# A five-stage model on one core: cumulative sums for the decay of the first attention, another order at its end, and bf16 products that nobody reads

## The diff under test

In the first attention the log-decays are summed once for all heads by a triangle that holds each image apart: once as heads x tokens (`cum_t`, a high and a low part, with 38 + 3 rows of mask values below), once as tokens x heads (`cum`). The exponent of a tile is then one product per head, which selects the head's two rows and the mask, and ACT's exponential adds the other sum as its bias, one instruction for each group of tokens. The weighted values move between q and k, the gate's halves between the scores. The group norm's moments are 16 x 2 numbers instead of 128 x 16, and two small products widen the factors. The last chunk is squared and summed by halves from PSUM, its root is made by ACT (ln, exp), and the last output product goes by halves. DoRA's norm moves into the second layer, and the splits of weight pieces 12 to 14 move behind the attention. `keep_busy(n)` issues n products of bf16 tiles of 128 x 512 into a PSUM tile that is overwritten later: 8 at the start, 9, 8, 15 and 9 behind the four norms, 23 and 7 in the routing.

```diff
+            def keep_busy(count, tile=None, numbers=None):
+                left, right = numbers or (constb("ident"), constb("select")[:, 0:512])
+                for _ in range(count):
+                    mm((acc[0][0] if tile is None else tile)[:, :], left, right, start=True, stop=True)
...
+            keep_busy(8, numbers=from_set)
...
             norm(0)
+            keep_busy(9, numbers=from_cst)
...
+                if c == 0:
+                    pe.wait_ge(la_done, 1)
+                    upto = const("neg_upto")
+                    for hf in range(2):
+                        p = open_tile("cum_t", hf)
+                        for gi, (t0, r) in enumerate(GRP):
+                            if t0 // HT == hf:
+                                o = t0 - hf * HT
+                                last = mm(p[0:64, o:o + r], la_twice[0:r, gi, :], upto[0:r, 0:r], start=True, stop=True)
...
                     for i in range(3):
                         r = GMAX if i < 2 else 76
-                        neg = constb("causal_t" if i < 2 else "causal_t2")
-                        pe.wait_ge(steps_done, 3 * c + i + 1)
                         p = open_tile("decay", c, i)
-                        for x in range(2):
-                            mm(p[0:r, 0:4 * r], after[0:r, 0:r], steps[x][i][0:r, 0:4 * r],
-                               start=(x == 0), stop=False)
-                        mm(p[0:r, 0:4 * r], constb("ident")[0:r, 0:r], neg[0:r, :],
-                           start=False, stop=True).then_inc(tiles_filled, 1)
...
+                        for hd in (2 * c + i,) if i < 2 else (2 * c, 2 * c + 1):
+                            sel = head_sel[hd // 8][:, hd % 8, 0:r]
...
+                            last = mm(out.rearrange("p (f t) -> p f t", f=2), sel, tok, start=True, stop=True)
...
+            weighted0(C0 - 1)
+            wo(C0 - 3, ((0, 0), (0, 1)))
+            group_sums(C0 - 1)
+            widened(C0 - 2)
+            wo(C0 - 3, ((1, 0), (1, 1))).then_inc(wo_mms, 1)
+            widened(C0 - 1)
...
+            wo(C0 - 2).then_inc(wo_mms, 1)
+            for hf in range(2):
+                wo(C0 - 1, ((0, hf), (1, hf)), ready=hf).then_inc(wo_mms, 1)
             norm(1)
-            pe.wait_ge(dora_sq, 4)
-            p = open_tile("fro")
-            mm(p[:, 0:4], const("ones"), fro[:, 0:4], start=True, stop=True).then_inc(tiles_filled, 1)
+            keep_busy(8)
...
             norm(2)
+            keep_busy(15)
...
             norm(3)
+            keep_busy(9)
...
+            keep_busy(23)
             pe.wait_ge(rank_done, 1)
...
+            keep_busy(7)
             pe.wait_ge(pick_done, 1)
... ScalarE
-                        A(decay[i][0:r, :], bank("decay", c, i)[0:r, 0:4 * r], ACT.Exp).then_inc(act_evac, 1)
...
+                        for x in range(4):
+                            gi, hd = (x, 2 * c + i) if i < 2 else (4 + x % 2, 2 * c + x // 2)
+                            last = A(decay[i][0:r, x * r:(x + 1) * r], bank("decay", c, i)[0:r, x * r:(x + 1) * r],
+                                     ACT.Exp, bias=cum[0:r, gi, hd:hd + 1])
...
+            A(gstd[0:16, :], gvar[0:16, :], ACT.Ln).then_inc(act_step, 1)
...
+            A(gstd[0:16, :], gstd[0:16, :], ACT.Exp, scale=-0.5).then_inc(last_rstd_done, 1)
... GpSimd
-            def decay_steps(c):
...
-                            last = G.tensor_tensor(out, take, upto, ALU.mult)
...
-                    settle(G.tensor_tensor(gstd, gvar, minus_half[:, :], ALU.pow))
-                    settle(G.tensor_scalar(gscale[l % 2], gstd, col("gn_w", l), 0.5, ALU.mult, ALU.mult))
...
+                    settle(G.tensor_tensor(gstd[0:16, :], gvar[0:16, :], minus_half[0:16, :], ALU.pow))
+                    widen(l)
```

More of the change, by code:

```diff
@@ L59 @@
 NVEC = 32
[L61 to L68, removed]
+FOLD = 64 + S + 3
+CST = dict(ident=(0, 128), mean=(128, 128), ones=(256, 128), neg_upto=(384, 128), head_sel=(512, H0),
+           gn_head=(528, 2), pos_of=(530, S), image_of=(568, 6 * B), iota=(664, CAP), desc=(673, E0),
+           position=(681, S))
+NCST = 719
+CSB = dict(ident=(0, 128), unseen_at=(128, GMAX), unseen=(242, 2 * GMAX + 76), causal=(546, 4 * GMAX),
+           causal2=(1002, 4 * 76), same_pos=(1306, 512), other_image=(1818, 128), select=(1946, 4096))
+NCSB = 6042
 def psum_order():
@@ L86, in psum_order @@
     add("dve", "la")
-    for c in range(C0 + 1):
+    for c in range(C0):
         if c < C0:
@@ L91, in psum_order @@
                     add("dve", "v0", c // 4, gi)
[L92 to L97, removed]
+            for hf in halves:
+                add("dve", "q0", c, hf)
+        if 1 <= c <= C0:
             for hf in halves:
@@ L100, in psum_order @@
         if c < C0:
-            for i in range(4):
-                add("dve", "score0", c, i)
             for hf in halves:
+                add("dve", "k0", c, hf)
+        if c == 0:
+            for hf in halves:
+                add("dve", "cum_t", hf)
+            add("dve", "cum")
+        if c >= 2:
+            add("dve", "gn_wide", c - 2)
+        if c < C0:
+            for i in range(3):
+                add("act", "decay", c, i)
+            for hf in halves:
+                for i in range(2):
+                    add("dve", "score0", c, 2 * hf + i)
                 add("act", "g0", c, hf)
-        if c >= 1:
+        if 1 <= c <= C0:
             add("dve", "gn", c - 1)
+    for hf in halves:
+        add("act", "pv0", C0 - 1, hf)
+    add("dve", "gn", C0 - 1)
+    add("dve", "gn_wide", C0 - 2)
+    add("dve", "gn_wide", C0 - 1)
     for w in range(2):
@@ L143, in psum_order @@
                 value(E0 * (c + 1) + e + 2)
+            if c == 0 and e == 5:
+                add("dve", "fro")
             if c < C1 - 1 and e == 6:
@@ L320, in build @@
         gsq = cut(T)
+        gated = lambda l: osb[l % 2] if l < C0 - 1 else q0[0]
         def by_group(piece):
             return (piece[:, 0:4 * GMAX], piece[:, 4 * GMAX:8 * GMAX], piece[:, 8 * GMAX:8 * GMAX + 4 * 76])
-        steps = [by_group(a[:, 2 * T:2 * T + 1216]) for a in (act_hi, act_lo)]
+        head_sel = [a[0:FOLD, 2 * T:2 * T + 8 * GMAX].rearrange("p (h j) -> p h j", h=8) for a in (act_hi, act_lo)]
         decay = by_group(cut(1216))
@@ L696, in wo, with weighted0, group_sums, widened @@
                                      (slice(None), slice(o + hf * HT, o + (hf + 1) * HT)), c == 0, c == C0 - 1)
-                last.then_inc(wo_mms, 1)
-            for c in range(C0 + 3):
+                return last
+            def weighted0(l):
+                pe.wait_ge(dve_evac, evacuated("v0", l // 4, 5))
+                pe.wait_ge(dve_evac, evacuated("score0", l, 3))
+                for hf in range(2):
+                    p = open_tile("pv0", l, hf)
+                    for par in range(2):
+                        for gi, (t0, r) in enumerate(GRP):
+                            if t0 // HT == hf:
+                                big = gi < 4
+                                a = att[par] if big else att[2]
+                                o = (gi if big else 2 * par + gi - 4) * r
+                                hd = 128 * (l % 4) + 64 * par
+                                last = mm(p[64 * par:64 * par + 64, t0 - hf * HT:t0 - hf * HT + r],
+                                          v0[l // 4][0:r, gi, hd:hd + 64], a[0:r, o:o + r],
+                                          start=True, stop=True)
+                    last.then_inc(tiles_filled, 1)
+            def group_sums(l):
+                pe.wait_ge(gsq_read, l + 1)
+                p = open_tile("gn", l)
+                for x in range(2):
+                    last = mm(p[0:16, 2 * x:2 * x + 2], gsum[:, 16 * x:16 * x + 16], const("gn_head"),
+                              start=True, stop=True)
+                last.then_inc(tiles_filled, 1)
+            def widened(l):
+                pe.wait_ge(gwide_done, l + 1)
+                p = open_tile("gn_wide", l)
+                for x in range(2):
+                    last = mm(p[:, 16 * x:16 * x + 16], gwide[0:16, x].rearrange("p h n -> p (h n)"), ident[0:16, 0:16],
+                              start=True, stop=True)
+                last.then_inc(tiles_filled, 1)
+            for c in range(C0):
                 if c < C0:
@@ L735, in _ @@
-                if c >= 3:
[L736 to L754, removed]
+                        for hd in (2 * c + i,) if i < 2 else (2 * c, 2 * c + 1):
+                            sel = head_sel[hd // 8][:, hd % 8, 0:r]
+                            if i < 2:
+                                out, tok = p[0:r, 0:4 * r], halves_t[:, :, 0:2 * GMAX]
+                            else:
+                                out, tok = p[0:r, 152 * (hd % 2):152 * (hd % 2) + 152], halves_t[:, :, 2 * GMAX:HT]
+                            last = mm(out.rearrange("p (f t) -> p f t", f=2), sel, tok, start=True, stop=True)
@@ L755, in _ @@
```

(127 more changed lines are left out.)

247 lines of the change are left out of this document (148 added, 99 removed).

## What the kernel has to compute

```python
def _L0_attn_ref(x, Wq, Wk, Wv, Wg, Wa, ba, Wo, gn_w, gn_b):   # 16 heads of 64
    q = silu(x @ Wq); k = silu(x @ Wk); v = x @ Wv
    log_alpha = -softplus(x @ Wa + ba)
    cum = cumsum(log_alpha, axis=1).transpose(0, 2, 1)
    diff = cum[:, :, :, None] - cum[:, :, None, :]
    decay = exp(where(causal, diff, -inf))
    attn = einsum('bhid,bhjd->bhij', q, k) * decay
    o = einsum('bhij,bhjd->bhid', attn, v)
    # group norm: mean and variance over (tokens, 64) of each image and head
    o = (o - mean) / sqrt(var + 1e-5) * gn_w + gn_b
    return (o * sigmoid(x @ Wg)) @ Wo
```

## The kernel as it stood

| | |
|---|---|
| time, median of 3 runs | 484.13 us (482.47 to 484.39) |
| the profiled execution | 485.03 us, span 483.2 us |
| granted PE clock, mean | 0.923 of full |
| PE busy | 414.3 us (86%) |
| DVE busy | 288.3 us (60%) |
| ACT busy | 173.0 us (36%) |
| POOL busy | 137.4 us (28%) |
| idle of PE before the last products with Wo (waits for the low parts) | 10.7 us, 3 times |
| longest idle of PE in the routing of the last layer | 6.1 us |

### Its profile

How to read it: one execution, slowest core, us unless ns; L and a number is a source line. 1 busy time by engine, 2 the same in 40 slices (tenths; PEclk the granted TensorE clock), 3 DMA queues, 4 the chain that set the end, 5 groups by cost and what they waited for, 6 DMA issues and landing times.

```text
span 483.2 us, 8610 instructions
## 1 busy us (share of the span) xinstructions
PE 414.3 (86%) x3401; PEld 371.5 (77%) x3401; DVE 288.3 (60%) x547; ACT 173.0 (36%) x361; POOL 137.4 (28%) x151
## 2 busy tenths in 40 slices
PE   6989988989787558999999998999797977579997
PEld 4668877778776446698998998998784664479997
DVE  0484456766585546765896787787754786640111
ACT  1354544145354237453135134225113334103231
POOL 0249898778896732110000000000000120010000
PEclk9979999999899669679999999999898989759997
DMA  8732210100121110163334355273000000004811
GB/s 307 275 88 85 98 45 1 43 1 23 43 68 43 45 43 0 45 194 102 113 105 135 96 166 163 71 239 103 0 1 1 3 4 1 1 0 133 266 39 52
DMA packets 15399, 39.16 MB, mean 81 GB/s; under 512 B 2744, under 2 KB 4280, under 8 KB 15232
## 3 DMA queue, kind: packets, MB, share of 16 engines
q1 hardware_dynamic: 13776, 37.11, 24.2%
q10 hardware_dynamic: 1584, 1.50, 0.9%
HBM read 37.83 MB, written 0.78 MB: 80 GB/s over the span
## 4 chain that ended last, share of the span: by engine, by line
PE 57%; DVE 21%; POOL 10%; issue 8%; ACT 3%; DMA 1%; DVEq 0%; ACTq 0%; POOLq 0%
PE ring L654 7%; PE ring L655 6%; PE ring L656 6%; POOL act_hl L1895 4%; PE ring L1068 3%; PE ring L1057 3%; PE ring L645 3%; PE acc L654 3%; POOL region_x L1924 3%; PE acc L656 3%; PE acc L655 3%; DVE act_hl L1642 3%; PE ring L634 2%; DVE region_x L1517 2%; DVE region_x L1613 2%
## 5 line engine op out<-in xcount | busy, mean ns | idle before, releaser
L654 PE MATMUL ring<-hn_hi,w_hi 128*128 128x304 f32 x256 | 83.2, 325 | 12.7 <-DVE region_x L1510 7.4
L655 PE MATMUL ring<-hn_lo,w_hi 128*128 128x304 f32 x256 | 79.5, 311 | 0.0
L656 PE MATMUL ring<-hn_hi,w_lo 128*128 128x304 f32 x256 | 79.3, 310 | 0.0
L654 PE MATMUL acc<-act_hl,w_hi 128*128 128x304 f32 x160 | 51.8, 324 | 13.3 <-DVE act_hl L1534 10.7
L654 PEld LDWEIGHTS ring<-hn_hi,w_hi 128*128 128x128 f32 x256 | 50.3, 197 | 16.8 <-DVE region_x L1510 8.6
L1943 POOL TENSOR_TENSOR region_x<-region_x 128x320 f32<-128x320 f32 x8 | 5.8, 724 | 180.3 <-DVE region_x L1725 180.3
L655 PE MATMUL acc<-act_hl,w_hi 128*128 128x304 f32 x160 | 50.7, 317 | 0.0
L656 PE MATMUL acc<-act_hl,w_lo 128*128 128x304 f32 x160 | 50.5, 316 | 0.0
L655 PEld LDWEIGHTS ring<-hn_lo,w_hi 128*128 128x128 f32 x256 | 50.3, 196 | 0.1
L656 PEld LDWEIGHTS ring<-hn_hi,w_lo 128*128 128x128 f32 x256 | 50.3, 196 | 0.0
L1881 POOL TENSOR_TENSOR w_lo<-raw,w_hi 128x1024 fp32r<-128x1024 f32 (+1 forms) x16 | 36.5, 2291 | 37.7 <-ACT w_hi L1158 37.6
(11 more groups left out here) (217 smaller groups left out, 823.2 us busy)
## 6 DMA issues: line engine op xcount, KB each, us to landing
raw<-in_pieces SPq DMA_DIRECT2D x26, 512.0 KB, 3.9
region_x<-onehot_rows SPq DMA_DIRECT2D x56, 152.0 KB, 3.6
region_x<-in_mlp SPq DMA_DIRECT2D x9, 512.0 KB, 4.9
raw<-in_mlp SPq DMA_DIRECT2D x7, 512.0 KB, 4.0
region_x<-in_patches SPq DMA_DIRECT2D x6, 288.0 KB, 5.1
csb<-in_csb SPq DMA_DIRECT2D x1, 1596.0 KB, 14.4
raw<-in_pieces SPq DMA_DIRECT2D x4, 256.0 KB, 2.9
region_x<-in_wlin ACTq DMA_DIRECT2D x6, 128.0 KB, 5.3
```

The source lines that it names most:

```text
L654: mm(out, w[0][cols_w], x[0][cols_x], start=start, stop=False)
L655: mm(out, w[0][cols_w], x[1][cols_x], start=False, stop=False)
L656: return mm(out, w[1][cols_w], x[0][cols_x], start=False, stop=stop)
```

## Expected

POOL (GpSimd) was taken to bind the first attention's loop. From 484 us, 17 (loop), 7.5 (end) and 9 (unread products) were taken off, giving 450.5; with new waits 452 us, range 443 to 465.

## On the chip

Faster: a run takes 4.9% less time than it did.

| | before | after |
|---|---|---|
| median | 484.19 us (482.47 to 484.39, 4 runs) | 461.13 us (458.14 to 462.19, 4 runs) |
| ratio | | 0.9506, 95% interval 0.9481 to 0.9531 |
| profiled execution, its span | 485.03, 483.2 us | 458.14, 456.3 us |
| granted clock, mean | 0.923 | 0.957 |

The kernel is 23.1 us faster; 32 were forecast, and the time lies inside the range. The profiled execution is the fastest of the four: the others took 460.3 to 462.2 us, at mean clocks of 0.959, 0.945 and 0.945. The profiled execution of the kernel before, at 485.03 us, was a little slower than its four runs. So stage times read from the two traces add up to 27 us, not to 23, and this has to be kept in mind.

What follows compares the result with a forecast made beforehand.

Steps and rivals of the forecast that it cites:

- GpSimd binds the loop, not TensorE: First attention's loop: POOL, busy 13.93 of 15 us beside PE's 11.41, binds; it falls to some 8 us a chunk.
- The rival, fewer products on TensorE: First attention's loop: PE as binder instead of POOL; the prediction rejects this and gives it no chance of its own.
- The loop saves 17 us: First attention's loop: 113 us become 96, from about 87 us of work at PE's pitch plus some waits on DVE.
- The end saves 7.5 us: Weighted values' end to last output product: 19.5 us become 12, without the 3.4 us power, with halved sums and DVE's shift.
- The unread products bring 9 us: Higher clock gives about 5 us from 197 to 212 us, and 4 behind patch product, third norm and in the routing.
- The 23 products in the routing would fit 4.9 of 6.1 us, and overrun at half clock: Routing: at an estimated 0.21 us each, the unread products fill 4.9 of 6.1 us of waiting, and overrun at half clock.
- The slow side of the forecast: ACT and DVE on the path for 3 us a chunk, unread products overrunning by 10 us: 489 us; chance of slower 0.02.

## Looking back

### Why the prediction was right or wrong

The main cause of the measured 23.1 us is that GpSimd no longer holds up the loop of the first attention. With its operand steps left out in seven of eight chunks, and all products of TensorE kept, the old kernel took 474.0 us instead of 484.9: 11.0 us, beside 15.0 for the whole rewritten attention. The unread products are the other 8.8 us: without them the new kernel took 470.0 us instead of 461.1. The time forecast, 452 us, was 9 us too low.

**GpSimd binds the loop, not TensorE: right.** Before, it was busy 13.93 of 15 us and TensorE 11.41; after, 6.30 and 14.94. The rival, fewer products on TensorE, was tried alone: with one product instead of three for each tile the old kernel took 487.1 us, not less than 484.9. The path was not quite the one forecast, which had TensorE's gaps end on GpSimd's steps and weight splits. In the old trace no gap ended on the steps. TensorE waited 5.0 us for the weights' low parts, which GpSimd makes in order behind the steps, and 7.4 us for score tiles that VectorE had to empty; VectorE in turn idled 9.6 us for the group norm's scale, which came from GpSimd. With the steps left out the waits for low parts were gone, 6.5 us of those for score tiles remained, and VectorE still waited 8.1 us in the loop for the scale. In all TensorE's idle time in the loop fell from 16.0 to 8.8 us; the other 3.7 of the 10.9 us that the loop gained are busy time, at a granted clock of 1.00 instead of 0.97. That run also made VectorE's instructions shorter (last section), which was not separated.

What gave the rest of the 15.0 us was not run alone. In the loop 3.4 us are left (105.0 us with the steps out, 101.6 in the new kernel without unread products). The old kernel with the steps out and one product a tile ran its loop in 99.8 us with the long power still in it, so fewer products are enough to explain them. The shorter power (0.79 us instead of 3.44) stands in the chain behind the loop; its own worth is not shown.

**The loop saves 17 us: the size came by luck.** In the profiled execution the loop fell from 115.9 to 98.6 us, by 17.3. But the forecast of 96 us was 87 us of TensorE's work and about 9 us of waits (for a stretch that it put at 113 us before), and the trace has 98 us of work and 0.6 us of waits. The work was too low because the time between two matmuls of 304 columns, 0.127 us, was read from a stretch of 10 us with 79 matmuls of which 15 are shorter; where such matmuls follow one another at full clock they start 0.139 us apart, which over the 324 of the loop is 4 us (an estimate); where the rest of the missing work lies is left open. The waits were too high because VectorE was busy 63 us in the loop, under 8 us a chunk, where 10 had been put. And the full clock throughout was luck as well: without unread products, and again with the same program up to there, the loop took 101.6 us, 14.3 less than before. In the run without any the granted clock was 0.66 for 10 us of the first chunk, which costs about 10 x (1 - 0.66) = 3.4 us (an estimate from those two rows).

**The end saves 7.5 us: this is the step that failed.** From the weighted values' end to the last output product's end it went from 19.5 to 16.0 us, 3.5 less, where the forecast had 12 us left, with a shorter power, sums by halves and the shift on VectorE. The chain of norm steps alone took that long: the last low parts were written 12.1 us after the weighted values (at 152.4 us). The output products behind it are no term that the forecast names. The last but one, which before ran inside the long wait for the last (at 167 to 170 us), now also comes late: its low part is written only at 150.6 us, after VectorE's scale and shift of the last chunk, and DoRA's products hold TensorE until 151.3. So 24 matmuls of 304 columns follow one after another from 151.2 to 156.3 us, and the first 13 of them at half clock, 0.25 us each instead of 0.14. This is read from the traces; no run put the product elsewhere.

**What the attention saved arrived smaller.** In the run without unread products the experts' gates began 17.7 us earlier than before, the MLP 16.8 us, and the end came 15.8 us earlier. By medians the attention's part is 15.0 us where 24.5 were forecast: loop and end were too large by 3 and 4 us, and the other 2 to 3 went behind the attention, in code that is nearly the same.

**The unread products bring 9 us: right in sum, wrong in its parts.** The forecast had put 5 us to the second layer's gates and 4 to the stretch behind the patches, the third norm and the routing together. From the trace without them to the profiled one with all 79, the stage of the second layer's gates shrank by 2.3 us (16.2 to 13.9) and the routing by 1.7 (25.9 to 24.2); the stage with the third norm, from the third attention's values to the routing, took 29.9 us in both. The stretch before the first score shrank by 3.5 us and the loop by 3.0, but these were not safe: with only the first 17 products, those in front, the first score came 1.9 us earlier than with none, the loop was no shorter, and the new kernel took 470.1 us, the same as with none. The traces differ by 11.1 us and the medians by 8.8, so which stages hold the 8.8 us is known only in part.

The clock in these rows has two levels, 1.2 and 2.4 GHz: where the attention ends, matmuls of 304 columns started 0.25 us apart at 0.50 and 0.14 us apart at 1.00. By the Trainium skill (TensorE: Matmul & The Clock Gate, "What's actually happening") half rate is the state of rest and activity lifts it. The trace agrees: from the first score to the first choice product of the second layer the kernel without unread products took 9.1 us at a granted clock of 0.64, and with them 6.8 us at 1.00. The old kernel with fewer products shows the other side: it had a mean clock of 0.902 instead of 0.923 and was no faster.

**The 23 products in the routing would fit 4.9 of 6.1 us, and overrun at half clock: the overrun happened.** They took 7.8 us (391.5 to 399.3) at a clock of 0.50 at first, and the wait that they fill was 6.1 us without them. From the first routing product to the gather the new kernel needs 18.1 us, and 17.8 without unread products, so the overrun cost little in sum; from there to the MLP it needs 6.1 instead of 8.1, at a clock of 1.00 instead of 0.73. The slow side of the forecast, waits of 3 us a chunk and 10 us of overruns, did not come about in that size; its 489 us also does not add up, as 24 and 10 us on 450.5 give 484.5.

### What to carry to other kernels

An engine that is busy 28% over the span can be the one that binds a stage: read the busy shares of a stretch as long as one pass of the loop, and try the suspect by leaving its work out. When a chain is shortened, list everything that stood in its shadow: work that was free behind a long wait is paid behind a short one. Work taken from TensorE where it does not bind can return as a lower clock; here 48 products fewer left the kernel no faster (487.1 us beside 484.9, at a mean clock of 0.902 beside 0.923), and 62 unread ones gave 9 us. And when a sum comes out right, look at its terms: here too little work and too many waits nearly cancelled.

### What the runs showed of the hardware

Two of VectorE's instructions with two inputs in SBUF took longer beside a busy GpSimd. These are its groups in the loop of the kernel before (42 to 158 us):

```profile
L1517 DVE SCALAR_TENSOR_TENSOR region_x<-region_x 128x608 f32<-128x608 f32 x6 | 14.3, 2382 | 6.2 <-POOL region_x L1916 6.2
...
L1489 DVE TENSOR_TENSOR region_x<-region_x 128x608 f32<-128x608 f32 x6 | 7.0, 1158 | 9.6 <-POOL region_x L1928 9.6
...
L1497 DVE TENSOR_REDUCE region_x<-region_x 128x16 f32<-128x608 f32 x7 | 5.5, 784 | 11.7 <-ACT region_x L1210 11.7
```

And the same three in the kernel after, from 40 to 139 us:

```profile
L1682 DVE SCALAR_TENSOR_TENSOR region_x<-region_x 128x608 f32<-128x608 f32 x6 | 7.3, 1216 | 0.0
L1662 DVE TENSOR_REDUCE region_x<-region_x 128x16 f32<-128x608 f32 x7 | 5.4, 778 | 0.0
...
L1654 DVE TENSOR_TENSOR region_x<-region_x 128x608 f32<-128x608 f32 x6 | 4.8, 792 | 0.2
```

The gating step fell from 2.38 to 1.22 us, and the scaling from 1.16 to 0.79, with the same shapes, while the sum, which reads one tensor, kept its 0.78. With the steps alone taken from the old kernel the two were at 1.80 and 0.79 us in the window of before. The Trainium skill (GPSIMD Engine Reference, "Key points") says that GpSimd shares its SBUF interfaces with VectorE and contends with instructions of two SBUF inputs; these rows agree. It was no part of the forecast and worked for the change: about 1.5 us of VectorE's time a chunk.

The same program does not get the same clock in each execution. Three of the kernel after's four runs took 460.3 to 462.2 us, at mean clocks of 0.945 to 0.959, and the profiled one 458.1 at 0.957, so the mean clock alone does not order them either.
